# Routed expert weights gathered straight from the fp32 inputs, without bf16 copies made beforehand

## What was changed

The two sets of bf16 copies, the casting transfers and the waits for them are gone. The same indirect gathers now read the fp32 inputs and cast to bf16 on the way into the same buffers. Issue order, waits on TensorE and the adding transfers are as before.

```diff
-    w1x = [dscr("w1x_%d" % c, [ROWS, W1LEN[c]]) for c in range(4)]
-    w2x = [dscr("w2x_%d" % c, [ROWS, W2LEN]) for c in range(4)]
...
-                for e in range(NEXP):
-                    rows = slice(128 * e, 128 * (e + 1))
-                    for c in range(4):
-                        for k in range(0, W1LEN[c], D):
-                            g.dma_start(w1x[c][rows, k:k + D], rw1[c][rows, k:k + D]).then_inc(cast[e], 16)
-                    for c in range(4):
-                        for k in range(0, W2LEN, W2LEN // 2):
-                            g.dma_start(w2x[c][rows, k:k + W2LEN // 2],
-                                        rw2[c][rows, k:k + W2LEN // 2]).then_inc(cast[e], 16)
-
...
-                                g.indirect_dma_start(w2s[c][:, :], None, w2x[c][:, :],
+                                g.indirect_dma_start(w2s[c][:, :], None, rw2[c][:, :],
...
-                    if j < NEXP:
-                        g.wait_ge(cast[j], 16 * CASTS)
...
-                                g.indirect_dma_start(w1s[c][:, :], None, w1x[c][:, :],
+                                g.indirect_dma_start(w1s[c][:, :], None, rw1[c][:, :],
```

More of the change, by code:

```diff
@@ L41 @@
 ROWS = NEXP * 128
-CASTS = NFC + 8
 FAR = 65536.0
@@ L131, in build_program @@
         v_rs, v_zero, st_zero = sem("v_rs"), sem("v_zero"), sem("st_zero")
-        cast = [sem("cast%d" % e) for e in range(NEXP)]
         t_rt, s_sig, v_tab, t_pos = [sem(n) for n in ("t_rt", "s_sig", "v_tab", "t_pos")]
```

## The program it belongs to

```python
xn = layernorm(x)                                  # x: 4 x 4096 x 2048, fp32
s  = attention(xn)                                 # causal, 4 groups of K and V, then proj
# feed-forward part, D = 2048, DFF = 1408, flat = xn as rows
h = relu(einsum('td,ndf->ntf', flat, shared_w1) + shared_b1[:, None, :])      # 2 shared experts
out = flat + einsum('ntf,nfd->td', h, shared_w2) + shared_b2.sum(0)
scores = sigmoid(flat @ centroids.T) + bias                                   # 16 routed experts
vals, idx = top_k(scores, 4)
gating = normalised vals, zero elsewhere
for e in range(16):
    hj = relu(flat @ routed_w1[e] + routed_b1[e])
    rout += (hj @ routed_w2[e] + routed_b2[e]) * gating[:, e:e+1]
result = x + s * silu(out + rout)
```

## The kernel as it stood

| what | value |
|---|---|
| measured, median of 3 runs (lowest to highest) | 5006.55 us (5001.98 to 5433.26) |
| the profiled execution's own time; its span | 4996.51 us; 4995.0 us |
| TensorE busy | 3459.5 us, 69% of the span |
| q0, the queue of GpSimd's transfers | 531.02 MB, 60.2% of 16 engines' span |
| q1, the queue of SyncE's transfers | 160.96 MB, 10.3% |
| TensorE idle before the first feed-forward products, released by `w1s<-sw` | 196.0 us |
| TensorE waits on DMA from 2400 us to the end | none |
| median time to landing of a `kxt<-xkv` load (1024 KB) | 25.1 us |

### One profiled run, no edit

The page is one execution under the profiler, slowest core; times in us unless marked ns, Lnnn a source line. Parts: engine busy times, 40 slices in busy tenths (PEclk is TensorE's granted clock), DMA queues, the critical chain, the costliest instruction groups (busy, mean ns, idle before and its releaser), DMA issues.

```text
span 4995.0 us, 60820 instructions; the slowest of 8 cores (4971.8 to 4995.0 us)
## 1 busy us (share of the span) xinstructions
PE 3459.5 (69%) x22742; PEld 2140.8 (43%) x22922; DVE 1222.2 (24%) x2783; ACT 957.8 (19%) x1366; POOL 862.8 (17%) x975
## 2 busy tenths in 40 slices
PE   0134433454443555404999999999999999999998
PEld 0012211221221222103666666666666666666554
DVE  3343453223225333200111111111111111111334
ACT  0012322222210111001222222222222222222222
POOL 0040000000000111000002333333333333332000
PEclk9996556676675777656999999999999999999999
DMA  5489999999999999999235556755656657413654
GB/s 174 140 127 147 144 139 156 161 143 157 161 136 118 120 119 118 119 106 118 77 120 156 150 143 181 204 147 145 186 144 178 161 154 213 122 16 73 181 194 160
DMA packets 185305, 712.75 MB, mean 143 GB/s; under 512 B 76974, under 2 KB 77358, under 8 KB 139840
## 3 DMA queue, kind: packets, MB, share of 16 engines
q0 software_dynamic: 136928, 531.02, 60.2%
q1 hardware_dynamic: 43344, 160.96, 10.3%
q10 hardware_dynamic: 4752, 16.88, 1.0%
HBM read 1159.47 MB, written 350.39 MB: 302 GB/s over the span
## 4 chain that ended last, share of the span: by engine, by line
PE 63%; DVE 11%; DMA 9%; issue 6%; ACT 5%; another core or an unknown queue 4%; DVEq 0%; SPq 0%; ACTq 0%; POOL 0%; POOLq 0%
PE psB L451 12%; PE psA L451 12%; PE psD L469 6%; PE psE L469 6%; PE psF L469 6%; PE psC L469 6%; DMA kxt<-xkv 5%; PE psG L299 3%; ACT xT L901 2%; PE psC L408 2%; PE psA L355 1%; PE psD L369 1%; PE psC L369 1%; DVE kst L539 1%
## 5 line engine op out<-in xcount | busy, mean ns | idle before, releaser
L451 PE MATMUL psA<-xT,w1s 128*128 128x256 bf16 x5552 | 666.2, 274 | 196.0 <-DMA w1s<-sw 196.0
L451 PE MATMUL psB<-xT,w1s 128*128 128x256 bf16 x5536 | 664.6, 274 | 3.4 <-DMA w1s<-sw 1.7
L451 PEld LDWEIGHTS psA<-xT,w1s 128*128 128x128 bf16 x5552 | 543.5, 98 | 268.1 <-issue 197.2
L451 PEld LDWEIGHTS psB<-xT,w1s 128*128 128x128 bf16 x5536 | 542.3, 98 | 76.0 <-issue 5.0
L775 DVE TENSOR_SCALAR ysb<-psC,tok 128x512 f32<-128x512 f32 x94 | 70.6, 751 | 1219.3 <-PE psC L469 1167.2
L299 PE MATMUL psG<-ident_sb,khib 128*128 128x128 bf16 x256 | 67.6, 264 | 404.9 <-ACT khib L845 333.7
L469 PE MATMUL psC<-w2s,hT 128*128 128x512 bf16 x1260 | 307.9, 384 | 18.3 <-DVE rr L803 6.9
L469 PE MATMUL psD<-w2s,hT 128*128 128x512 bf16 x1386 | 320.2, 380 | 0.0
L469 PE MATMUL psF<-w2s,hT 128*128 128x512 bf16 x1386 | 320.0, 380 | 0.0
L469 PE MATMUL psE<-w2s,hT 128*128 128x512 bf16 x1386 | 319.9, 380 | 0.0
L1011 POOL DMA_INDIRECT w2s<-w2x,widx x188 | 185.9, 989 | 701.6 <-PE psF L469 349.1
(11 more groups left out here) (238 smaller groups left out, 3834.5 us busy)
## 6 DMA issues: line engine op xcount, KB each, us to landing
w1x<-rw POOLq DMA_DIRECT2D x176, 512.0 KB, 612.6
w2x<-rw POOLq DMA_DIRECT2D x128, 704.0 KB, 651.6
kxt<-xkv SPq DMA_DIRECT2D x32, 1024.0 KB, 25.1
wstg<-wq POOLq DMA_DIRECT2D x8, 2048.0 KB, 9.6
xt<-xq SPq DMA_DIRECT2D x16, 1024.0 KB, 17.7
wstg<-proj POOLq DMA_DIRECT2D x8, 2048.0 KB, 8.6
scr_kv<-khib SPq DMA_DIRECT2D x32, 512.0 KB, 15.9
xrow<-scr_q ACTq DMA_DIRECT2D x32, 512.0 KB, 6.4
```

The lines of the kernel that those rows point to most:

```text
L451: ins = t.matmul(psH[n % 2][:, 0:TOK], w1s[c][:, o + dc * 128:o + (dc + 1) * 128], xT[:, dc, :], start=(dc == 0), stop=(dc == NDC - 1))
```

## On the chip

The edit saved 1.6% of the run time.

The changed kernel takes 4,923.23 us (median of 4 runs) beside 5,004.26 us of the kernel before in the same comparison: a ratio of 0.9839, 95% interval 0.9816 to 0.9861. The prediction said 4,790 us, 4,630 to 5,000: the time is inside that range and faster, as forecast, but by 81 us (79 between the traces' spans, 4,995.0 and 4,916.0) where 217 were forecast.

What follows compares the result with a forecast made beforehand. It took the DMA engines, kept full by casts up to 2307 us, then TensorE in the routed tiles as the bounds. 5007 - 390 early + 170 routed gave about 4,790 us, range 4,630 to 5,000.

Steps and rivals of the forecast that it cites:

- 30 us K/V load: Early stage, eight rounds: without casts each K/V row load falls to about 8 us, 8 x 22 = 175 us saved.
- the first w1 would no longer be queued behind the casts: Hand-over to the feed-forward part: the 191 us until the first shared w1 becomes some 10 us, 180 us saved.
- the row load and its neighbours: Early stage, a 25 us row load on the chain: it and its neighbours give 35 us.
- casting loads keep the engines full for 35 us per half expert: Routed tiles: 5.8 MB of weights per half, cast in flight; 16 experts with two halves ask for 1,120 us of DMA.
- adds delayed behind them hold the in-order GpSimd program: Routed tiles: 51 us of DMA against 46 per half costs 5 us a half, 10 to 12 an expert, about 170 us.
- the sum's terms: Whole kernel: 5007 us, less 390 early gain, plus 170 routed loss, about 4,790 us.
- the early term: Stage up to 2307 us: gain of about 390 us from K/V loads, row load and first w1 without casts.
- The way to a slower time that was named: Routed tiles: every expert stalls TensorE 35 us, clock falls; 560 us against 390 saved, 5,180 us; slower by over 2%: 0.15.

## Afterwards

### Why the prediction was right in direction and too hopeful in size

**The main cause.** The time fell by only 1.6% because two large effects nearly cancel. Without the casts ahead the first feed-forward product starts 306 us earlier (mean over the cores), where 390 had been forecast. The stage behind it takes 174 us longer (219 on the slowest core), since every routed weight is now read as fp32 and cast while the tiles run. Both halves were measured alone. With the casts gone but gathers of half the bytes, from one small bf16 copy, the later stage was back at 2,678 us (2,686 before) and the kernel took 4,709 us. With the casts kept and only the gathers changed, the stage took 158 us more and the kernel 5,123 us.

**How the routed stage loses it.** One new expert on core 1 after the change: GpSimd's issues (start, duration, idle before), TensorE around them, and the DMA share (second last column) in 5 us steps.

```profile
3704.04 1.61 POOL L1014 DMA_INDIRECT acc<-ysb,tok  x1 [0.27 <-issue]
3740.86 1.56 POOL L1014 DMA_INDIRECT acc<-ysb,tok  x1 [35.22 <-DMA acc<-ysb,tok]
3742.69 1.06 POOL L1021 DMA_INDIRECT w1s<-rw,widx  x1 [0.27 <-issue]
...
3719.32 1.91 PE L446 MATMUL psA<-xT,w1s 128*128 128x256 bf16 x16
...
3760.35 3.57 PE L446 MATMUL psB<-xT,w1s 128*128 128x256 bf16 x16 [16.89 <-DMA w1s<-rw,widx]
```

```profile
3730.00:3735.00 5.00, 5.00 (x25) 2.27 (x24) 1.57 (x3) 0.00 (x0) 0.00 (x0) 1.00 0.94 173
3735.00:3740.00 5.00, 5.00 (x25) 2.25 (x23) 1.50 (x2) 0.00 (x0) 0.00 (x0) 1.00 0.49 102
3740.00:3745.00 5.00, 3.46 (x17) 1.36 (x14) 1.50 (x2) 0.00 (x0) 3.60 (x3) 1.00 0.46 33
3745.00:3750.00 5.00, 0.00 (x0) 0.00 (x0) 0.00 (x0) 0.00 (x0) 3.92 (x5) 0.85 1.08 215
3750.00:3755.00 5.00, 0.00 (x0) 0.00 (x0) 0.00 (x0) 0.00 (x0) 3.92 (x5) 0.50 0.98 152
3755.00:3760.00 5.00, 0.00 (x0) 0.00 (x0) 0.00 (x0) 0.00 (x0) 1.73 (x2) 0.50 1.00 165
```

The first add is issued at 3704 behind the w2 gather, which fills the engines until about 3735. The add lands at about 3740; all the while GpSimd waits for it, and so does the w1 gather behind it in the program, though w1's buffers are free once the product that ends at 3721 has read them. From 3735 to 3745, while the last of the add lands and GpSimd issues the next transfers, the engines are half idle (0.49 and 0.46). Then TensorE stands 16.9 us until the first piece of w1 is there, and its granted clock falls to 0.50, which is 1.2 of its 2.4 GHz: the 16 matmuls at 3760 take 3.57 us where those at 3719 took 1.91. The Trainium skill says in "DMA: Bandwidth & Descriptors", section "Anatomy of one DMA", that DMA engines do not wait on semaphores: the wait is held by the issuing sequencer before dispatch. The trace agrees: it is GpSimd that idles 35.22 us, and nothing of w1 is queued meanwhile.

The chain of core 1 shows this expert after expert:

```profile
3704.04 36.04 DMA acc<-ysb,tok
3745.32 34.04 DMA w1s<-rw,widx
...
3814.40 36.22 DMA acc<-ysb,tok
...
3922.68 31.26 DMA acc<-ysb,tok
...
4024.81 29.95 DMA acc<-ysb,tok
```

Here an expert has two tiles, 2 x 41.4 us where nothing waits, and the adds stand 102 to 110 us apart: 19 to 27 us lost an expert. On core 1 the 219 us are 123 us of waiting for w1 (104.6 + 18.4), some 49 us by which the w1 matmuls themselves take longer, part of them at the lower clock (693.4 + 685.2 us busy against 666.3 + 663.2 on this core before), and about 40 us of shorter waits of the same matmuls (23.4 for ScalarE's `hT`, 16.6 put down to issue).

**Order and capacity.** With the w1 gathers issued between a tile's two adds, so that the first add no longer holds them, and the same bytes, the stage took 2,774 us: 86 of the 174 us back, and about 4,800 us in all. This part is shown. What is left stands beside DMA engines 0.91 to 0.93 busy, and with the adds cut to 64 of 2,048 columns, in the old order, the stage took 2,713 us, 147 less. That the remaining 88 us are capacity is argued from these two and not shown: the narrow adds also shortened the wait for adds, from 863.8 to 392.6 us on the slowest core, and no run had both changes.

**Point by point.**

- The prediction took the 30 us K/V load on the chain of each of eight rounds down to 8 us and booked the difference, 8 x 22 = 175 us, as saved. This is the step that failed. On core 2 the K/V stage, from its first to its last K product, fell by 78 us, from 668 to 590 (another 18 came ahead of it). The landing did fall from 25.1 to 7.4 us at the median, but a load is issued two blocks ahead of its use, and most of it ran beside a block of 128 rows, 12.3 us of VectorE, ScalarE and transposes, that is there in any case. A duration on the chain was taken for a wait. VectorE's waits in one round of the kernel before show what the loads really cost:

```profile
1330.94 2.29 DVE L539 TENSOR_REDUCE kst<-kxt 128x1 f32<-128x2048 f32 x1 [7.16 <-DMA kxt<-xkv]
1348.47 2.29 DVE L539 TENSOR_REDUCE kst<-kxt 128x1 f32<-128x2048 f32 x1 [5.14 <-DMA kxt<-xkv]
```

  7.16 + 5.14 us in the round, not 22; 8 times that is 98 us, and over the whole stage VectorE's waits for these loads come to 85.7 us.
- That the first w1 would no longer be queued behind the casts, for 180 us, with 35 more for the row load and its neighbours: right. From the attention's last matmul to the first product 235 us became 23 on core 2, 212 saved for 215.
- That casting loads keep the engines full for 35 us per half expert, that adds delayed behind them hold the in-order GpSimd program, and that this stalls TensorE by 5 us a half, about 170 us in all: right in mechanism (the w1 load above took 34 us), and 174 us in the mean over the cores. That the sum met so well is in part luck: TensorE waited for w1 alone, never for w2, 117 us in the mean over the cores; most of the rest is slower matmuls and shorter waits of the kind counted on core 1 above, which this sum did not have.
- What the sum left out is the spread of the cores; it reckoned on one core and let its gain stand for that of the slowest. The cores ended within 23 us of each other before (4,971.8 to 4,995.0) and within 99 us after (4,817.0 to 4,916.0). The mean core gained 132 us, the slowest only 79, and the slowest is the metric. Why core 1 lost 219 us in the routed stage and core 2 only 132 is open; no run here isolates it. It is not chance alone: with the casts kept, and with the w1 gathers between the adds, core 2 was again the one with the shortest stage (2,787 and 2,744 us).
- So of the 220 us that the sum's terms made (390 - 170) 79 came, and the other 141 are 84 us of the early term (306 for 390), 4 us of the routed mean and 53 us of spread (132 - 79).
- The way to a slower time that was named, 35 us of stall for every expert, did not come: 174 us over 16 experts are 11 us each.

### What to carry to other kernels

A transfer's duration on the chain is not what its removal gives: look at the idle time it causes at its consumer (here 12 us in a round, not 22), and at the next chain behind it. A program that issues transfers in order and also waits for some of them to land holds back everything that stands after that wait; put prefetches into free buffers ahead of it, as the reordered kernel did for 86 us with the same bytes. When work moves from one stretch of the program to another, compare it burst by burst with the window it has there, and ask how far the slowest core may stand from the mean: here it lost 219 us where the mean lost 174.

### What the runs showed of the hardware

In the full 5 us steps shown above, with a DMA share of 0.94 to 1.00, the casting gathers write 152 to 173 GB/s of bf16, and so read twice that as fp32; amid the routed tiles of the kernel before, with bf16 gathers, a full 10 us stretch (3070 to 3080 us on core 2) moved 424 GB/s. An add of 128 rows is not light itself, and its landing is longer than its load. In the kernel before one ran by itself on core 1, issued at 2869.89 us; GpSimd was released 9.6 us after that issue had ended, and the engines were full for some 6 us of it:

```profile
2872.00:2874.00 2.00, 2.00 (x21) 1.80 (x19) 0.00 (x0) 0.50 (x2) 0.00 (x0) 1.00 1.12 78
2874.00:2876.00 2.00, 2.00 (x20) 1.79 (x19) 0.00 (x0) 0.47 (x1) 0.00 (x0) 1.00 0.98 201
2876.00:2878.00 2.00, 2.00 (x21) 1.79 (x19) 0.00 (x0) 0.47 (x1) 0.00 (x0) 1.00 1.10 229
```

In the 2 us ahead of these the share was 0.03, in the 2 us behind them 0.12, so a program that waits for each add to land before it issues more leaves the engines idle at both ends. And a TensorE pause of 17 us was followed by matmuls at half clock, so a stall costs more than its length: on core 1 the w1 matmuls were 49 us slower beside 123 us of waiting for w1.
